# Low-rank conditional layer: the two units of a group issue their main products in turn

**Profile.** How to read it: one execution, slowest core, us unless ns; L and a number is a source line. 1 busy time by engine, 2 the same in 40 slices (tenths; PEclk the granted TensorE clock), 3 DMA queues, 4 the chain that set the end, 5 groups by cost and what they waited for, 6 DMA issues and landing times.

```text
span 71.1 us, 1762 instructions
## 1 busy us (share of the span) xinstructions
PE 66.9 (94%) x716; PEld 51.0 (72%) x716; DVE 47.8 (67%) x70; ACT 50.3 (71%) x86; POOL 12.1 (17%) x26
## 2 busy tenths in 40 slices
PE   5999999999999999999999999999999999999910
PEld 2326868688678887878878888878788868778900
DVE  1229874759999939833997397273987597474840
ACT  0859389158699399569987996089978993685520
POOL 3000400840395400030004000300013001200000
PEclk9999999999999999999999999999999999999995
DMA  0999999999999999999999998935252616036794
GB/s 0 218 393 376 310 379 421 390 411 434 398 411 418 428 406 368 375 418 428 387 385 380 348 361 350 393 119 207 92 212 83 270 35 281 14 124 279 305 335 136
DMA packets 7207, 21.47 MB, mean 302 GB/s; under 512 B 800, under 2 KB 2464, under 8 KB 7200
## 3 DMA queue, kind: packets, MB, share of 16 engines
q1 hardware_dynamic: 6912, 21.11, 77.6%
q10 hardware_dynamic: 288, 0.26, 1.2%
HBM read 12.98 MB, written 8.39 MB: 301 GB/s over the span
## 4 chain that ended last, share of the span: by engine, by line
PE 94%; DVE 1%; ACT 1%; issue 0%
PE py L364 63%; PE py L448 12%; PE pz L431 11%; PE py L455 5%; PE py L379 3%; DVE raw L312 1%; ACT py L246 1%
## 5 line engine op out<-in xcount | busy, mean ns | idle before, releaser
L364 PE MATMUL py<-x_hi,w_hi 128*128 128x512 f32 (+1 forms) x64 | 26.1, 408 | 0.0
L364 PE MATMUL py<-x_lo,w_hi 128*128 128x512 f32 (+1 forms) x64 | 24.7, 386 | 0.0
L364 PE MATMUL py<-x_hi,w_lo 128*128 128x512 f32 (+1 forms) x64 | 24.5, 383 | 0.0
L312 DVE TENSOR_TENSOR raw<-py,raw 128x512 f32<-128x512 f32 (+1 forms) x31 | 19.6, 667 | 6.8 <-ACT py L246 6.7
L246 ACT ACTIVATE py<-py 128x512 f32<-128x512 f32 (+1 forms) x31 | 16.4, 559 | 8.2 <-PE py L448 6.9
L293 DVE TENSOR_TENSOR x_lo<-raw,x_hi 128x1024 fp32r<-128x1024 f32 x12 | 16.5, 1378 | 5.5 <-ACT x_hi L228 5.5
L238 ACT COPY py<-bias 128x512 f32<-128x512 f32 (+1 forms) x29 | 15.6, 570 | 2.6 <-DVE raw L312 2.6
L364 PEld LDWEIGHTS py<-x_hi,w_hi 128*128 128x128 f32 x64 | 12.0, 188 | 3.7 <-ACT w_hi L219 0.2
L228 ACT CAST x_hi<-raw 128x1024 fp32r<-128x1024 f32 x12 | 12.5, 1042 | 2.1 <-DMA raw<-packed 2.1
L364 PEld LDWEIGHTS py<-x_hi,w_lo 128*128 128x128 f32 x64 | 12.0, 188 | 2.8 <-DVE w_lo L282 0.2
L201 POOL COPY z<-z 64x256 f32<-64x256 f32 x16 | 7.1, 442 | 39.2 <-DVE z L300 38.7
(11 more groups left out here) (20 smaller groups left out, 10.9 us busy)
## 6 DMA issues: line engine op xcount, KB each, us to landing
raw<-packed SPq DMA_DIRECT2D x12, 768.0 KB, 7.9
outT<-raw SPq DMA_DIRECT2D x14, 512.0 KB, 5.7
raw<-packed SPq DMA_DIRECT2D x8, 256.0 KB, 4.5
raw<-packed SPq DMA_DIRECT2D x8, 128.0 KB, 5.4
outT<-raw SPq DMA_DIRECT2D x3, 256.0 KB, 2.1
w_raw<-wT ACTq DMA_DIRECT2D x2, 128.0 KB, 3.8
outT<-raw SPq DMA_DIRECT2D x2, 128.0 KB, 2.1
cond_fc<-bias_in SPq DMA_DIRECT2D x1, 129.0 KB, 4.5
```

The costliest lines, as they stand in the source:

```text
L312: nc.vector.tensor_tensor(x, y_of(u), x, ALU.add).then_inc(added, 1)
L364: return nc.tensor.matmul(y_of(u), w[:, c, o * P:(o + 1) * P], x[g % XR][:, c * BANK + lo:c * BANK + hi], start=u < LATE_BIAS and (n, c) = ...
```

**Timings so far.**

| what | value |
|---|---|
| time, median of 3 runs | 73.78 us (72.52 to 73.8) |
| the profiled execution's own time | 72.81 us |
| its span in the profile | 71.1 us |
| TensorE products, busy | 66.9 us, 94% of the span |
| ScalarE, VectorE, busy | 50.3 us (71%), 47.8 us (67%) |
| chain that ended last | 94% TensorE: main products (L364) 63%, finish (L448) 12%, ranks (L431) 11% |
| granted TensorE clock, mean | 0.99 |

**Reference program.**

```python
z1 = einsum('bfi,bir->bfr', x, v) / 256       # v = u = fside, one matrix per sample
z  = einsum('bfr,bor->bfo', z1, u) / 16
y  = einsum('bfi,oi->bfo', x, W) + fc_bias + z + b
out = x + gelu(y)                             # exact gelu
```

**Change tried.**

`main(g)` no longer runs its two units one after the other through `unit`. It waits for the seeds of both, and then gives out the products by half c and pass n, the one of unit 2g and that of unit 2g + 1 in turn. Their number, shapes and operands stay. It acts on groups 3 to 14; the first units, unit 4, unit 5 and the last group are given out as before.

```diff
             def main(g):
                 wait_x(g)
                 for u in (2 * g, 2 * g + 1):
-                    last = unit(u)
+                    wait_seed(u)
+                for c in range(C):
+                    for n in range(len(PASSES)):
+                        for u in (2 * g, 2 * g + 1):
+                            last = main_pass(u, n, c)
                 last.then_inc(main_done, 1)
```

**Effect.** Change in run time: +1.9%.

| what | before | after |
|---|---|---|
| median time | 73.59 us (6 runs, 72.52 to 73.8) | 74.52 us (6 runs, 74.17 to 75.37) |
| ratio to before | | 1.0194, 95% interval 1.0146 to 1.0243 |
| profiled execution, its span | 72.81 us, 71.1 us | 74.49 us, 72.8 us |
| granted clock, mean | 0.99 | 1.00 |

What follows compares the result with a forecast made beforehand. The prediction took TensorE to bound the kernel. Direct effect nil plus 1.39 us of waiting in group 3 on 73.78 gave 75.17 us, stated as 75.0 for the spread of the runs before, range 73.7 to 75.8.

Steps and rivals of the forecast that it cites:

- TensorE sets the end, so a delay in group 3 goes through to the end: Whole kernel: TensorE is 94% of the chain, and nothing downstream of group 3 has slack to swallow a delay.
- Alternating banks has no effect of its own: Main products: the same bank costs a following product nothing visible, so alternation wins nothing; direct effect nil.
- The first unit of group 3 is held back by its six products, 1.39 us: Group 3: its first six products wait for the second unit's late seed, starting at about 18.20, not 16.81: 1.39 us later.
- the 0.22 us that TensorE was said to idle: Before the change, group 3: TensorE idles 0.22 us for the second unit's late seed.
- Later groups escape, by 0.8 us of slack: Groups after group 3: the corresponding seed ends at 39.40, its group begins at about 40.24, so no added wait.
- the seeds move with TensorE: Later groups: seeds shift along with TensorE, so the 0.8 us of slack stays; no separate size given.
- The sum, 75.0 us: Whole kernel: 73.78 + 1.39 = 75.17 us, stated as 75.0 because the runs before spread over 1.3 us.
- The way to the other side, 0.012 us saved on each product: Alternation shortens 144 products by some 0.012 us each, 1.7 us in all, giving about 73.5 us; no separate chance given.

**Why the prediction was right, and where one step was not.**

The cause of the loss is one wait. In the changed kernel group 3 may not start until ScalarE has written the bias of its second unit, unit 7, into that unit's bank (the seed), and that comes too late: TensorE stands from the end of unit 5 until then, and the stretch from unit 5 to the end of group 3 takes 5.87 us in place of 4.45. With these early waits put into the kernel before, and no product moved, the same stretch took 5.98 us and the kernel 1.0227 times its old time. With the alternation kept only in groups 6 to 14, where each seed is early, it took 0.9985 times (0.995 to 1.002).

- **TensorE sets the end, so a delay in group 3 goes through to the end.** Right. Of 1.42 us lost there, none came back: from the ranks (the products into `pz`) after group 5 to the last main product the trace shows 40.16 us against 40.15 before.
- **Alternating banks has no effect of its own.** Right. It was read from the one place where the kernel before changed banks between products, at the same 0.23 us as elsewhere. In the changed kernel the products of a later group go out every 0.227 us, at every one a change of bank, and before every 0.227 us in one bank.
- **The first unit of group 3 is held back by its six products, 1.39 us.** Right, 1.42 us by the traces. The time of the seed itself hangs on the gelu and the residual of unit 0 and did not move: it starts 2.21 us after unit 5 in both kernels. With half of the first unit put ahead of the wait, 0.69 us were lost, half as much. One reading beside the sum was off: the 0.22 us that TensorE was said to idle for this seed in the kernel before are a weight load's. The products around it start at 17.97, 18.20 and 18.49 us, 0.23 and 0.29 apart, so that wait delayed them by some 0.06 us.
- **Later groups escape, by 0.8 us of slack.** True of the changed kernel, but the argument was too wide. The slack was read in one later pair of groups and taken to hold for all. For group 5 it did not: in the kernel before, the seed of unit 11 ended at 24.42 + 0.59 = 25.01 us, and the group began at 24.73. It escaped only because the delay in group 3 moved TensorE back by more than the seed, which the prediction had not weighed: for this group the step came out by luck. With group 3 alone put back in its old order (1.0044 times the old time, 1.000 to 1.0088), this second wait came out, and in the trace 0.51 us were lost between group 3 and the ranks after group 5, 0.42 of them by the start of group 5. That the seeds move with TensorE was wrong just there, too: between the two kernels group 4 moved by 1.67 us (21.86 to 23.53) and the seed of unit 11 by 0.58 (24.42 to 25.00). It waits for a residual that VectorE took up, in the kernel before, at 23.71 us, behind two instructions for the low part of x that ran from 19.19 us for 4.27 us.
- **The sum, 75.0 us.** The measured median is 74.52. The loss of 1.39 us in the sum is close to what the ratio gives (0.0194 x 73.59 = 1.43 us) and to the 1.46 us of the traces from unit 5 on; the medians lie only 0.93 us apart. The forecast stood on an earlier median of before, 73.78 us from three runs, and took 0.17 us off the sum for their spread. The runs of the changed kernel spread over 1.2 us (74.17 to 75.37), so the 0.5 us between forecast and median isn't taken apart further.
- **The way to the other side, 0.012 us saved on each product.** Fell. The 108 products of groups 6 to 14 would have brought 1.3 us in the last stretch, and that differs by 0.01 us.

The Trainium skill, on the page "TensorE: Matmul & The Clock Gate", section "The mechanism" of its part on packing small matmuls, says that matmuls start and end strictly in program order, with no reordering. The trace agrees: the products of unit 6, whose own bank had been ready since ScalarE's seeds of 9.90 to 11.51 us, stood until 18.48 behind the wait for unit 7, which the program puts ahead of them.

**What to carry to other kernels.**

When two streams of work are interleaved, the second's wait becomes the first's as well: before interleaving, look for each pair at the moment when the second stream's input is ready against the start of the first, and do it for every pair, the early ones above all, since a later group had 0.8 us to spare, while group 5 lacked 0.3 and group 3 lacked 1.4. Before paying anything for a change of order, look in the old trace for a place where the new neighbourhood already occurs, here one change of bank per unit. A wait that is gone in the changed kernel may only be covered by an earlier one, and comes out when that is mended.

**What the runs showed of the hardware.**

In the later groups of these kernels, products of 128x512 that add to PSUM go out every 0.227 us whether neighbours add to one bank or to two in turn. Nothing in the granted clock answered either: the changed kernel's stretches 21.48 to 29.30 and 29.30 to 69.46 us have (us, busy time of PE, PEld, DVE, ACT and POOL with their rows, PEclk, DMA share, GB/s):

```profile
21.48:29.30 7.82, 7.82 (x93) 6.22 (x96) 6.46 (x8) 6.50 (x12) 1.93 (x3) 1.00 1.02 386
29.30:69.46 40.16, 40.14 (x479) 32.52 (x478) 27.00 (x38) 29.84 (x52) 3.96 (x10) 1.00 0.66 254
```

That is the upper level, 2.4 GHz, in both. Nor does the stand of 1.27 us in front of group 3 show: none of the page's forty slices of granted clock is under nine tenths.

```profile
PEclk9999999999999999999999999999999999999999
```

The Trainium skill, on the page "TensorE: Matmul & The Clock Gate", section "A second HAM failure mode: psum-queue depth-cycling", tells of a kernel that cycled through banks, idled a little between groups of matmuls, and had its clock swing between the two levels. Here, in groups 3 to 14, the bank changes at every product and the clock stays at 1.00: in this kernel the change of bank by itself does not bring that about.
